# Adapter chain: bias rows made in place by two engines, two small loads moved later

## What was changed

The base bias is now loaded twice, into two partitions (96 and 97) of a tile that is used only later, by ACT's queue ahead of the indices. ACT rounds both rows to fp32r in one instruction behind `a_round(0)`. One DVE instruction behind `a_rest(0)` then writes rows 96 and 97 of `b_stack`: it multiplies the rounded rows by a column of the identity (0 for row 96, 1 for row 97) and subtracts the raw rows, which gives minus the bias in row 96 and rounded minus raw in row 97. The matching rows of `h_stack` are -1, written by ACT as its first activation (out of the identity, scale 0, bias -1) where GpSimd wrote 1 before. The two DMAs between tiles are gone. GpSimd issues the coefficients' load behind `b_rest(1)` and the last bias's load behind the four diagonal additions to layer 3's weights; both were issued in its first 9 us.

```diff
-        bias0 = sb("bias0", [1, D])
-        bias0_hi = sb("bias0_hi", [1, D], F32R)
-        bias0_lo = sb("bias0_lo", [1, D], F32R)
+        bias_raw = y_n[1][3 * Q:3 * Q + 2]
+        bias_hi = y_n[0][3 * Q:3 * Q + 2].bitcast(F32R)
...
         # gpsimd
-            pool.dma_start(bias0[:], base_b.rearrange("(a b) -> a b", a=1)).then_inc(bias0_ld, 16)
             pool.wait_ge(ident_ok, 1)
-            nc.gpsimd.memset(h_stack[3 * Q:P].bitcast(F32), 1.0).then_inc(ones_ok, 1)
-            pool.wait_ge(ones_ok, 1)
-            pool.dma_start(coeff_all[:], coeff.rearrange("(a b) -> a b", a=1).broadcast_to([P, NB])).then_inc(coeff_ld, 16)
...
             for k in range(C):
                 pool.wait_ge(base_ld[k], 16)
                 add_diag(base_raw, k, base_diag_ok)
-            pool.dma_start(bias3[:], b3.rearrange("(a b) -> a b", a=1).broadcast_to([P, D])).then_inc(bias3_ld, 16)
             b_rest(0)
             b_rest(1)
+            pool.dma_start(coeff_all[:], coeff.rearrange("(a b) -> a b", a=1).broadcast_to([P, NB])).then_inc(coeff_ld, 16)
             b_rest(2)
             for k in range(C):
                 pool.wait_ge(w3_ld[k], 16)
                 add_diag(w3_raw, k, w3_diag_ok)
+            pool.dma_start(bias3[:], b3.rearrange("(a b) -> a b", a=1).broadcast_to([P, D])).then_inc(bias3_ld, 16)
...
         # scalar
+            act.dma_start(bias_raw, base_b.rearrange("(a b) -> a b", a=1).broadcast_to([2, D])).then_inc(bias0_ld, 16)
             for k, v in enumerate((ids_lora, ids_w1, ids_w2)):
                 act.dma_start(ids[:, k * NB:(k + 1) * NB], v.rearrange("(a b) -> a b", a=1)).then_inc(ids_ld[k], 16)
...
+            act.wait_ge(ident_ok, 1)
+            nc.scalar.activation(h_stack[3 * Q:P], ident[3 * Q:P], ACT.Copy, scale=0.0, bias=-1.0).then_inc(ones_ok, 1)
             x_round(0, 0)
-            act.wait_ge(bias0_ld, 16)
-            nc.scalar.activation(bias0_hi[:], bias0[:], ACT.Copy).then_inc(bias_hi_ok, 1)
             units_round(base_hi, BASE)
             a_round(0)
-            act.wait_ge(bias_lo_ok, 1)
-            for n, part in enumerate((bias0_hi, bias0_lo)):
-                row = b_stack[3 * Q + n:3 * Q + n + 1]
-                act.dma_start(row.bitcast(F32), part[:].bitcast(F32)).then_inc(bias0_put, 16)
+            act.wait_ge(bias0_ld, 16)
+            nc.scalar.activation(bias_hi, bias_raw, ACT.Copy).then_inc(bias_hi_ok, 1)
             b_round(0)
...
         # vector
             x_rest(0, 0)
-            dve.wait_ge(bias_hi_ok, 1)
-            nc.vector.tensor_tensor(bias0_lo[:], bias0[:], bias0_hi[:].bitcast(F32), ALU.subtract).then_inc(bias_lo_ok, 1)
             units_rest(base_lo, base_hi, BASE)
             a_rest(0)
+
+            dve.wait_ge(bias_hi_ok, 1)
+            nc.vector.scalar_tensor_tensor(b_stack[3 * Q:3 * Q + 2], bias_hi.bitcast(F32), ident[3 * Q:3 * Q + 2, 3 * Q + 1:3 * Q + 2],
+                                           bias_raw, ALU.mult, ALU.subtract).then_inc(bias_ok, 1)
             b_turn(0)
...
         # tensor, first_layer0
-                pe.wait_ge(bias0_put, 2 * 16)
+                pe.wait_ge(bias_ok, 1)
                 lora_bias(0)
```

More of the change, by code:

```diff
@@ L98, in adapter_chain @@
         bias0_ld = sem("bias0_ld")
-        bias0_put = sem("bias0_put")
         bias3_ld = sem("bias3_ld")
@@ L116, in adapter_chain @@
         bias_hi_ok = sem("bias_hi_ok")
-        bias_lo_ok = sem("bias_lo_ok")
+        bias_ok = sem("bias_ok")
         base_diag_ok = sem("base_diag_ok")
```

## The program it belongs to

```python
x = x + x @ base_weight.T + base_bias + (x @ lora_A_w[i0].T) @ lora_B_w[i0].T   # layer 0, i0 by sample
x = x + x @ w1[i1].T                                                            # layer 1, i1 by sample
x = x + x @ w2[i2].T                                                            # layer 2, i2 by sample
x = x + x @ W.T + b3 + (x @ (2 * mask - 1)) * coeff[b]                          # layer 3
```

## The kernel as it stood

| What | Before |
|---|---|
| Time, median of 3 | 158.77 us (158.58 to 160.74) |
| Profiled execution | 158.76 us, span 156.6 us |
| PE busy | 139.7 us (89% of the span) |
| DVE busy | 106.8 us (68%) |
| ACT busy | 95.6 us (61%) |
| POOL busy | 71.1 us (45%) |
| Share of the DMA queue of SyncE | 86.3% of 16 engines' span |
| Mean granted TensorE clock | 0.989 |

### One profiled run, no edit

How to read it: one execution, slowest core, us unless ns; L and a number is a source line. 1 busy time by engine, 2 the same in 40 slices (tenths; PEclk the granted TensorE clock), 3 DMA queues, 4 the chain that set the end, 5 groups by cost and what they waited for, 6 DMA issues and landing times.

```text
span 156.6 us, 2421 instructions
## 1 busy us (share of the span) xinstructions
PE 139.7 (89%) x700; PEld 105.2 (67%) x700; DVE 106.8 (68%) x176; ACT 95.6 (61%) x148; POOL 71.1 (45%) x48
## 2 busy tenths in 40 slices
PE   6895989998968639999997999999979999998893
PEld 6773868877923437858885688668864886684471
DVE  0472647689559598589646998596378994888721
ACT  3453835683694859684847757876557489457310
POOL 5513030293653934993570409971901269705000
PEclk9999999999999996999999999999999999999999
DMA  4769799999999999999999999999999950000011
GB/s 166 250 232 292 240 196 266 236 263 294 197 322 188 189 206 191 262 385 254 215 287 202 254 202 350 352 191 299 204 243 207 338 233 0 31 36 0 0 70 68
DMA packets 34035, 32.94 MB, mean 210 GB/s; under 512 B 2214, under 2 KB 27814, under 8 KB 32998
## 3 DMA queue, kind: packets, MB, share of 16 engines
q1 hardware_dynamic: 33808, 32.51, 86.3%
q0 software_dynamic: 144, 0.27, 0.8%
q10 hardware_dynamic: 70, 0.00, 0.0%
HBM read 30.68 MB, written 2.10 MB: 209 GB/s over the span
## 4 chain that ended last, share of the span: by engine, by line
PE 66%; DVE 13%; DMA 6%; ACT 6%; issue 4%; POOL 2%; SPq 1%; ACTq 0%; DVEq 0%; POOLq 0%
PE ps L846 12%; PE ps L776 9%; PE ps L769 8%; PE ps L771 8%; PE ps L770 8%; PE ps_xt L731 7%; DMA b_stack<-bias_lo 4%; DMA base_raw<-_L_cond_base_weight_dram 3%; DVE w_lo L578 3%; DVE x_lo L549 2%; DVE w_t L558 2%; PE ps_wt L715 2%; PE ps_wt L725 2%; DVE m L607 2%; PE ps L790 1%
## 5 line engine op out<-in xcount | busy, mean ns | idle before, releaser
L353 POOL TENSOR_TENSOR w_lo<-w_t,w_hi 128x1024 fp32r<-128x1024 f32 x22 | 52.0, 2390 | 33.4 <-ACT w_hi L415 33.3
L456 ACT ACTIVATE ps_wt<-m,coeff_neg,coeff_two 128x512 f32<-128x512 int32 x32 | 24.7, 777 | 12.6 <-DVE m L607 11.8
L846 PE MATMUL ps<-m,x_t 128*128 128x512 f32 x56 | 26.9, 605 | 2.6 <-DVE m L607 2.1
L365 POOL TENSOR_TENSOR b_stack<-b_t,b_stack 32x512 fp32r<-32x512 f32 x8 | 12.4, 1554 | 34.2 <-ACT b_stack L439 34.2
L549 DVE TENSOR_TENSOR x_lo<-ps_xt,x_hi 128x512 fp32r<-128x512 f32 x24 | 16.3, 688 | 17.0 <-ACT x_hi L404 17.0
L415 ACT ACTIVATE w_hi<-w_t 128x1024 fp32r<-128x1024 f32 x24 | 24.4, 1048 | 3.7 <-DVE w_t L558 3.5
L607 DVE TENSOR_TENSOR m<-ps_wt,w_t 128x512 f32<-128x512 f32 x32 | 21.1, 667 | 2.0 <-ACT ps_wt L456 1.9
L558 DVE STREAM_TRANSPOSE w_t<-w_own 128x512 f32<-128x512 f32 x32 | 20.5, 679 | 0.0
L731 PEld LDWEIGHTS ps_xt<-ident,x_n 128*128 128x128 f32 x128 | 16.3, 160 | 6.0 <-issue 3.9
L731 PE MATMUL ps_xt<-ident,x_n 128*128 128x128 f32 x128 | 20.2, 285 | 0.1
L846 PEld LDWEIGHTS ps<-m,x_t 128*128 128x128 f32 x56 | 9.7, 190 | 12.9 <-issue 8.3
(11 more groups left out here) (99 smaller groups left out, 232.7 us busy)
## 6 DMA issues: line engine op xcount, KB each, us to landing
w_own<-in_L_cond_weight_dram SPq DMA_DIRECT2D x48, 256.0 KB, 7.9
m<-in_mask_Bx4096x_ik_dram SPq DMA_DIRECT2D x8, 1024.0 KB, 10.3
base_raw<-in_L_cond_weight_dram SPq DMA_DIRECT2D x16, 256.0 KB, 9.4
x_n<-in_x_dram SPq DMA_DIRECT2D x8, 256.0 KB, 7.5
out_dram<-y_n SPq DMA_DIRECT2D x7, 256.0 KB, 8.6
base_raw<-_L_cond_base_weight_dram SPq DMA_DIRECT2D x4, 256.0 KB, 4.3
w_raw<-in_L_cond_W_dram SPq DMA_DIRECT2D x4, 256.0 KB, 6.2
b_raw<-in_L_cond_lora_B_w_dram SPq DMA_DIRECT2D x24, 32.0 KB, 5.2
```

The costliest lines, as they stand in the source:

```text
L353: nc.gpsimd.tensor_tensor(lo[:, a:e], t_[:, a:e], hi[:, a:e].bitcast(F32), ALU.subtract).then_inc(lo_ok, 1)
L456: nc.scalar.activation(sign_bank(c), mask_raw[b % 3][:, c], ACT.Identity, scale=coeff_two[:, b:b + 1], bias=coeff_neg[:, b:b + 1]).then_in ...
L846: last = nc.tensor.matmul(layer3_bank(b), x3_t[b % 2][:, c], m3[b % 3][:, c], start=(c == 0), stop=(c == C - 1))
```

## A guess before measuring

The prediction took TensorE's wait at the first lora_bias, then TensorE's work with no chain wait for loads from 16 us, as the bound: 158.77 - 0.9 = 157.9 us, range 156.7 to 159.5 us.

## Timing with the edit

The kernel now needs 0.69% more time.

The change makes the kernel slightly slower, by less than the 2% that the prediction's chances are about. The median is 160.34 us (159.05 to 165.19, 21 executions) against 159.14 us (158.34 to 163.42, 21 executions) for the kernel before; the ratio is 1.0069, with a 95% interval of 1.0045 to 1.0093. The prediction said 157.9 us, with a range of 156.7 to 159.5 us.

The account below looks back on a forecast made before the run.

Parts of the forecast that it names:

- the prediction's chances: Whole kernel: faster by over 2% had a chance of 0.07, within 2% 0.88, slower by over 2% 0.05.
- a gain of 0.9 us: First lora_bias matmul: its start was to move from 15.5 to 14.6 us.
- the DMAs between tiles leave the path at the start: First lora_bias matmul, at 15.51 us after 1.94 us idle: the DMA of the bias's rest no longer ends its wait.
- GpSimd's rest of b_stack is the next wait: First lora_bias matmul: it waits for GpSimd, which ended at 13.82 us and moves to about 14.5 us.
- the later index loads should hide: Kernel start: loading the indices later, like the new ScalarE constant, was to add no time.
- most of the gain is kept: From 16 us on: no chain wait is for a load, TensorE is busy 19.18 of 20 us, so 0.9 us is taken off.
- the moved load could take 256 KB / 253 GB/s = 1.0 us: Saturated queue ahead of weights and masks: 1.0 us of load plus 0.55 us of issue, gain lost, giving 160.3 us.
- The other term of that case: GpSimd before its first weight rest of layer 1: issuing the moved load takes 0.55 us.
- the clock may fall longer or shorter: Clock of 0.63 from 58 to 62.6 us: shifted TensorE idle times may change it, widening the range both ways; unsized.

## Afterwards

### Why the prediction was wrong

The measured 160.34 us lie above the range of 156.7 to 159.5 us, and the kernel became slower where a gain of 0.9 us was forecast.

The main cause is the load of the last bias, which the forecast moved at no cost. It brings 256 KB, and the change moves it from about 8 us, where the DMA engines had slack, to about 33 us, where they are full. Moved alone, in the kernel before, it raised the time from 159.16 to 160.64 us. Put back alone, in the changed kernel, it lowered the time from 160.77 to 159.21 us. And 256 KB of useless bytes, issued by SyncE at about 27 us in the kernel before with nothing else touched, gave 160.76 us against 159.15. All three agree on 1.5 to 1.6 us between medians, of ten executions each for the kernels with an edit; executions of one kernel differ by 2 to 6 us, so the tenths mean little. The whole change measured 1.2 us in its first 21 executions and 1.6 us in the ten later ones. With the load left out altogether and GpSimd writing zeros in its place, the changed kernel took 159.19 us.

Point by point:

- *That the DMAs between tiles leave the path at the start, and GpSimd's rest of b_stack is the next wait:* right. The matmul behind it waits for GpSimd after the change.
- *That this is worth 0.9 us there:* right in kind, undersized. The matmul came 1.9 us earlier in one profile (13.65 us) and 1.1 us in another (14.41 us), against 15.51 us. With the old DMAs between tiles and only the last bias's load moved late it started at 13.48 us, so in these profiles the DMA priced here held the matmul up only beside that load, and moving the load would have freed it too. Another part is the base weights: GpSimd ended its last addition to them at 6.8 us (6.35 + 0.46) in the profile with 13.65 us and 8.0 us (6.63 + 1.39) in the kernel before. Executions differ in this: with the last bias's load left out it ended at 8.3 us (7.85 + 0.46) and the matmul started at 15.13 us.
- *That the later index loads should hide:* not always. In the three profiles with the old order of ScalarE's queue SyncE's first load that needs an index was issued at 4.05 or 4.06 us. With the bias loads ahead of the indices it was 4.06 and 4.07 us in two profiles, and 4.43, 4.51 and 4.53 us in three, where SyncE had waited 0.4 to 0.5 us for the indices. What this is worth at the end wasn't separated.
- *That most of the gain is kept, since no wait of the chain from 16 us on is for a load:* this is the step that failed. The sum 158.77 - 0.9 has no term for the moved load, and this was the reason given. That no load ends a wait says that the loads are in time, not by how much. Here it was by 0.7 us: the last of the layer-2 blocks of sample 2 was issued at 41.5 us in the kernel before and landed 11.8 us later, at 53.3 us, and VectorE began with them at 54.02 us. TensorE's 19.18 busy microseconds of 20 between 24 and 44 us say nothing on it, as the blocks issued from 32.69 us on are used from 47.24 us on. With the last bias's load early again, VectorE began with these blocks 0.83 us sooner, but SyncE had issued no load sooner; VectorE then waited 1.24 us for the next blocks and began them at 59.88 us, against 59.42 us before. So even that kernel, with the new bias rows and the late coefficients, took 159.21 us against 159.16: the rest of the change brought nothing.
- *That the moved load could take 256 KB / 253 GB/s = 1.0 us ahead of weights and masks, with 160.3 us as the outcome:* this was the stronger case and was given too little weight, though the DMA shares of the two stretches, 0.83 and 1.14, spoke for it. Its 160.3 us, next to the measured 160.34, is in part luck: in SyncE's queue the load took about what was priced (from the weight blocks that the kernel before issues at 32.69 us to those at 45.13 us the lag behind it grew by 1.0, 1.1 and 1.3 us in the three profiles with the late load, and by -0.1 and 0.3 us with the load early or left out), but in the time it measured 1.5 to 1.6 us. A lag of 0.3 to 2.5 us was there already ahead of the late load in those three profiles, which it doesn't explain. The other term of that case, 0.55 us for GpSimd's issue, isn't needed: with GpSimd untouched the loss was the same.
- *That the clock may fall longer or shorter:* right as a note. The stretch from 58 to 62.6 us had a granted clock of 0.63 before and 0.64 after (means of time at the two levels, 1.2 and 2.4 GHz), but in the first profile of the changed kernel TensorE did 1.99 us of work in it instead of 4.60 us, and the clock was still at 0.60 from 62.6 to 67 us, where it was 1.00 before. TensorE had been busy 7.29 of 14 us ahead of it, against 8.49 us before. Matmuls followed each other at 0.43 us there, where it is 0.23 us at the full clock. The twelve matmuls behind TensorE's wait there took 4.33 us before (57.17 to 61.50 us), 5.28 us in the first profile (60.62 to 65.90 us) and 4.65 us in the second (58.24 to 62.89 us), so 0.3 and 0.95 us of the loss in these two profiles are matmuls at the lower level. That may be why the load costs more than its time in the queue; no run kept the two apart.

Most of the loss is made by about 60 us. In the eight profiles, of executions of 158.55 to 163.11 us, VectorE's start on the layer-1 blocks of sample 3 ranges over 3.5 us, from 59.42 us in the kernel before to 62.90 us in the first profile of the changed kernel, and the device time less that start only over 1.5 us (98.7 to 100.2 us).

A later start went with a longer time too. With the last bias's load early again and 12 extra transposes ahead of the first lora_bias, which then started at 15.89 us instead of 14.42 us, the kernel took 160.88 us instead of 159.21. In that profile, however, the loads were late as well (VectorE could begin with the layer-2 blocks of sample 2 at 56.56 us instead of 53.19 us), and what made them late stays open. A picture that fits is that work and loads arrive at 53 to 60 us nearly together: who makes the work earlier waits for the loads, and who makes the loads later pays. That a later start alone pays isn't shown.

One rule of the Trainium skill bears on the main cause. *DMA: Bandwidth & Descriptors*, section "Issuing engines are not separate DMA queues", says that transfers issued by different engines run on the same 16 DMA engines and interleave. The measurements agree: the late load is issued by GpSimd, and the loads that come late are SyncE's; the same bytes issued by SyncE cost the same (160.76 us against 160.64 us).

### What to carry to other kernels

Before a load is moved, read the DMA share of the stretch that it leaves and of the one that it enters: a load in a stretch with slack is free (leaving it out altogether gave 159.19 us against 159.21 us), and in a full one it holds up the loads behind it, here by 1.5 to 1.6 us of the kernel's time, whichever of the two engines issued it. A chain without DMA waits isn't proof of slack in the loads; before a gain at the start is carried to the end, ask when the data of the next stages land, as an earlier engine may only wait longer for them.

### What the runs showed of the hardware

VectorE's subtraction of one half of the layer-1 weights of sample 1 took 2.35 us before and 3.18 us in the second profile of the changed kernel, with the same operands. GpSimd's half of the same weights is shown beside it. The kernel before:

```profile
34.24 2.40 POOL L353 TENSOR_TENSOR w_lo<-w_t,w_hi 128x1024 fp32r<-128x1024 f32 x1
...
35.38 2.35 DVE L578 TENSOR_TENSOR w_lo<-w_t,w_hi 128x1024 fp32r<-128x1024 f32 x1 [0.26 <-ACT w_hi L415]
```

The changed kernel, second profile:

```profile
33.31 0.56 POOL L373 DMA_DIRECT2D bias<-in_L_cond_b_dram  x1 [0.31 <-POOL w_raw L342]
33.89 2.40 POOL L348 TENSOR_TENSOR w_lo<-w_t,w_hi 128x1024 fp32r<-128x1024 f32 x1
...
34.21 3.18 DVE L573 TENSOR_TENSOR w_lo<-w_t,w_hi 128x1024 fp32r<-128x1024 f32 x1 [0.25 <-ACT w_hi L412]
```

In both, VectorE ends 1.1 us after GpSimd does (37.73 after 36.64 us, 37.39 after 36.29 us), however early it began, and with GpSimd writing zeros instead of issuing the load it was again 37.84 after 36.76 us. A later pair of the same size in the kernel before fits too: VectorE began at 142.24 us, took only 1.81 us and ended at 144.05 us, 1.1 us after GpSimd (142.97 us). It looks as if VectorE did its work only once GpSimd was done; the 0.56 us issue ahead of GpSimd's half makes VectorE's half longer through that. *SBUF — State Buffer* of the Trainium skill, section "SBUF: two separate sides", describes this as an exclusive lock on a pair of ports, which a VectorE operation with two inputs in SBUF and a GpSimd operation that reads SBUF hold for a whole instruction in turn. The three traces agree. It isn't what made the kernel slower: with 256 KB of useless bytes loaded by SyncE in the kernel before, and GpSimd untouched, the subtraction took 2.34 us and the kernel lost its 1.6 us in full.

A single issue on SyncE's queue, usually 0.33 to 0.37 us for these loads, took 0.99 us in the first profile of the changed kernel at 16.8 us, and 1.68 us at 17.2 us in the profile with 12 extra transposes ahead of the first lora_bias. The DMA engines weren't full meanwhile: in the first of these their share was 0.79 from 16.8 to 17.3 us and 0.42 from 17.3 to 17.8 us. The loads behind it start later too (19.43 against 18.90 us before, and 20.49 us). No run tells what holds it.
